# Attention kernel between two quantised feed-forward layers: first maxima moved among the last projections, minus maximum split on GpSimd and turned on VectorE

### Which function is being tuned?

```python
x = x + 0.5 * ffn(layernorm(x))                    # x: [4, 2048, 512]
x = x + attention(layernorm(x))
x = x + 0.5 * ffn(layernorm(x))

def ffn(x):                                        # int8 weights, int8 activations
    x_scale = max(absmax(x, row), 1e-6) / 127
    x_q = clip(round(x / x_scale), -128, 127)
    return (x_q @ weight_q.T) * x_scale * weight_scale + bias

def attention(x):                                  # 16 heads of 32, f32
    q, k, v = heads(x @ Wq.T + bq), heads(x @ Wk.T + bk), heads(x @ Wv.T + bv)
    q, k = rope(q), rope(k)
    return merge(softmax(q @ k.T / sqrt(32)) @ v) @ Wo.T + bo
```

### What does the change do?

- The last key units (of tiles 14, 15 and, moved, 11) and then the value units of the last five tiles end phase one. Each unit has three thirds of four matmuls, and after each third TensorE makes one slot of maxima (beside some of the late key units in part two or none): all 16 of head 0 and the first six of head 1, which before ran partly after the last unit and at the start of phase two.
- The minus maximum is split into its two parts by GpSimd (on 128 x 8 elements, between two of its adds), and turned by a 32 x 32 block transposition of VectorE. No TensorE transposition and no bank of the maxima is used for it. Four transfers write the rows, not two.
- In the quantisation ScalarE's second pass is gone: TensorE transposes the rounded f32 values, and the copy out of the bank takes the rounding constant off and makes bf16.
- The scaling of the second norm moves from VectorE to ScalarE; the first two tiles of x are loaded first; the bf16 identity is gone; the square root's table is loaded at the start; the q, k weights are split one piece per step.
- The high and low parts of the output weight are made at the end of phase one; the eight adds of the output bias to x1 move from the end of phase one into GpSimd's work in heads 1 to 8. The reciprocals of a head's sums are spread over four pairs of tiles.

```diff
-    act.wait_ge(rounded, g + 1)
-    act.activation(xq[:, g % 2, :], xn[:, g % 2, :], ACT.Identity, bias=-ROUND).then_inc(quantised, 1)
-
-
-def transpose_xq(pe, g, xq, bank, id_bf, quantised, t1):
...
+def transpose_rounded(pe, g, xn, bank, id_f, rounded, t1):
+    pe.wait_ge(rounded, g + 1)
     for c in range(KC):
-        mm = pe.transpose(bank[:, c * P:(c + 1) * P], xq[:, g % 2, c * P:(c + 1) * P], id_bf[:])
+        mm = pe.transpose(bank[:, c * P:(c + 1) * P], xn[:, g % 2, c * P:(c + 1) * P], id_f[:])
     mm.then_inc(t1, 1)
 
 
 def copy_xqT(act, g, bank, xqT, t1, ffn, xqT_done):
+
     wait(act, ffn, g - 1)
     act.wait_ge(t1, g + 1)
-    act.activation(xqT[:, g % 2], bank.rearrange("p (c q) -> p c q", c=KC),
-                   ACT.Copy).then_inc(xqT_done, 1)
+    act.activation(xqT[:, g % 2], bank.rearrange("p (c q) -> p c q", c=KC), ACT.Identity,
+                   bias=-ROUND).then_inc(xqT_done, 1)
...
+def minus_maximum(dve, h, nm, mx, done):
+    dve.tensor_reduce(nm[:, h % 2, :], mx[:, h % 2], AX.X, ALU.max, negate=True).then_inc(done, 1)
+
+
+def split_minus_maximum(pool, h, made, nm, m_parts, done, split, turned):
+
+    hi, lo = m_parts[:, 0:NQ].bitcast(F32R), m_parts[:, NQ:2 * NQ].bitcast(F32R)
+    pool.wait_ge(done, made + 1)
+    wait(pool, turned, made)
+    pool.tensor_copy(hi, nm[:, h % 2, :]).then_inc(split, 1)
+    pool.wait_ge(split, 2 * made + 1)
+    pool.tensor_tensor(lo, nm[:, h % 2, :], hi, ALU.subtract).then_inc(split, 1)
+
+
+def turn_minus_maximum(dve, made, m_parts, m_turned, split, turned, row):
+    wait(dve, row, 16 * N_ROWS * made)
+    dve.wait_ge(split, 2 * made + 2)
+    dve.transpose(m_turned[:], m_parts[:]).then_inc(turned, 1)
+
+
+def load_rows_of_minus_max(sp, made, q_rows, m_turned, turned, row):
+
+    sp.wait_ge(turned, made + 1)
+    rows = q_rows[ROWS:ROWS + 2, :].bitcast(F32).rearrange("n (r q) -> n r q", r=NQ)
+    for b in range(N_ROWS):
+        part = slice(b * SQUARE, (b + 1) * SQUARE)
+        sp.dma_start(rows[:, :, part], m_turned[b * SQUARE:b * SQUARE + 2 * NQ, :]).then_inc(row, 16)
...
+LATE_QK = N1 - 2
 
 
 def has_qk(g):
@@ -200,12 +232,13 @@
 
 
     steps = {}
+    late = LATE_QK + LO + 2
     for g in range(N1):
         if has_qk(g):
-            lag = LO + TPC if g < OWN // P else LO + 2
-            steps.setdefault(g + lag, []).extend([(g, 0), (g, 1)])
+            at = late + 2 if g == LATE_QK - TPC + 1 else g + LO + TPC if g < N3 else g + LO + 2
+            steps.setdefault(at, []).extend([(g, 0), (g, 1)])
     for g in range(N1):
-        at = g + LO + 1 if g < N3 else N1 + LO - 2 + (g - N3) // 2 if g < N3 + 3 else LAST_K + g - N3 - 2
+        at = g + LO + 1 if g < N3 else g + LO + TPC + 1 if g < N3 + 3 else late + 3 + g - N3 - 3
...
-        return PIECES[2 * (t - 2):2 * (t - 1)] if t >= 2 else []
+        return PIECES[2 * (t - 2):2 * (t - 1)] if t in (2, 3) else PIECES[t:t + 1] if t >= 4 else []
 
 
     FIRST_SLOTS = [2 * q + half for half in range(2) for q in range(NQ)]
-    FIRST_IN_STEP = {STEPS - 1 - n: (SLOTS - 4 - 2 * n, SLOTS - 3 - 2 * n) for n in range(SLOTS // 2 - 1)}
-    FIRST_AT_END = (SLOTS - 2, SLOTS - 1)
+    LATE_K, LATE_V = [(LATE_QK + 1, n) for n in range(2)], [(g, 2) for g in range(LATE_QK - TPC + 1, N1)]
+    BESIDE_LATE_K = [((), (), (0,)), ((), (1,), ()), ((2,), (), (3,)), ((), (4,), ()), ((5,), (), (6,))]
+    LATE_UNITS = [(LATE_QK, 1), *LATE_K, *[(LATE_QK - TPC + 1, n) for n in range(2)]]
+    FIRST_BESIDE = dict(zip(LATE_UNITS, BESIDE_LATE_K))
+    FIRST_BESIDE.update({u: tuple((SLOTS // 2 - 1 + 3 * v + n,) for n in range(3)) for v, u in enumerate(LATE_V)})
+    LATE = STEP_OF[LATE_QK, 0]
...
+            if r == len(ROTATED) - 2:
+
+                sp.wait_ge(unit, units_of_chunks(range(CHUNKS), (0, 1)))
+                load_rows(sp, d, 1, *first_rows[1], rows_loaded[1])
+                sp.dma_start(wo_raw[:], d["woT"].rearrange("(c p) n -> p c n", p=P)).then_inc(wo_loaded, 16)
+
+        load_rows_of_minus_max(sp, 0, first_rows[0][0], m_turned, m_turn, m_row)
...
+            h, slot = (0, FIRST_SLOTS[n]) if n < SLOTS else (1, n - SLOTS)
+            maximum(dve, h, slot, scores_bank(n), mx, a_used)
+            if n == SLOTS - 1:
+                dve.wait_ge(a_used, SLOTS)
+                minus_maximum(dve, 0, nm, mx, nm_done)
+            if n == SLOTS:
+                turn_minus_maximum(dve, 0, m_parts, m_turned, m_split, m_turn, m_row)
...
+                dve.wait_ge(y_scaled, 2 * gy + 1)
+                dve.tensor_scalar(statistic(sm, gy, 25), statistic(sm, gy, 22), statistic(sm, gy, 24), -1.0,
+                                  ALU.mult, ALU.mult).then_inc(y_scaled, 1)
             for g, n in units:
+                early, later, last = FIRST_BESIDE.get((g, n), ((), (), ()))
+                for m in (*early, *later):
+                    first_maximum(m)
                 if n == 1:
                     evacuate_rope(g, 1)
                 elif n == 2:
                     evacuate_v(g)
-            if t == 2:
+                elif t >= LATE:
+                    evacuate_rope(g, 0)
+                for m in last:
+                    first_maximum(m)
+            if t == 1:
+                dve.wait_ge(small_loaded, 16 * 2)
+                dve.tensor_scalar(hb[:], hb[:], 0.5, None, ALU.mult).then_inc(ready, 1)
                 dve.wait_ge(ffn_loaded, 16 * 2)
                 dve.tensor_copy(wf[:], w_int).then_inc(ready, 1)
-            for n in FIRST_IN_STEP.get(t, ()):
-                first_maximum(n)
-        for n in FIRST_AT_END:
-            first_maximum(n)
-        dve.wait_ge(a_used, SLOTS)
-        dve.tensor_reduce(nm[:, 0, :], mx[:, 0], AX.X, ALU.max, negate=True).then_inc(nm_done, 1)
-        dve.wait_ge(nm_done, 1)
+        dve.wait_ge(a_used, SLOTS + AHEAD)
...
+        act.activation(statistic(sm, STATS - 1, 30), statistic(sm, STATS - 1, 31), ACT.Sqrt).then_inc(root_ready, 1)
...
+                act.wait_ge(y_scaled, 2 * g + 2)
+                act.activation(y[:], x_of(g), ACT.Identity, bias=statistic(sm, g, 25),
+                               scale=statistic(sm, g, 24)).then_inc(y_done, 1)
...
+        act.wait_ge(roped, 2 * len(ROTATED))
+        act.wait_ge(wo_loaded, 16)
+        act.activation(wo_hi[:], wo_raw[:], ACT.Copy).then_inc(wo_hi_done, 1)
...
-            pool.tensor_tensor(x1_all[:, g, :], x1_all[:, g, :], bo[:], ALU.add).then_inc(x1o_done, 1)
+        pool.wait_ge(root_ready, 2)
+        split_minus_maximum(pool, 0, 0, nm, m_parts, nm_done, m_split, m_turn)
+        for b in range(2):
+            pool.wait_ge(rl_stored[b], 16 * ((len(ROTATED) + 1 - b) // 2))
+        pool.wait_ge(wo_hi_done, 1)
+        pool.wait_ge(m_split, 2)
+        pool.tensor_tensor(wo_lo[:], wo_raw[:], wo_hi[:], ALU.subtract).then_inc(wo_split, 1)
+        pool.wait_ge(wo_split, 1)
...
+                if (g, n) in FIRST_BESIDE and i % KC == KC - 1:
+                    for m_slot in FIRST_BESIDE[g, n][i // KC]:
+                        first_scores(m_slot)
...
     MAX_PAIR = (NT - AHEAD) // 2 - 1
-    TURN_PAIR, TILE_SUM_PAIR, SUM_PAIR, COPY_PAIR = 5, 1, 2, 3
-    INVERT_PAIRS, PIECES = (3, 4), 4
+    TURN_PAIR, SPLIT_ADD = MAX_PAIR + 1, 5
+    TILE_SUM_PAIR, SUM_PAIR, COPY_PAIR = 1, 2, 3
+    INVERT_PAIRS = (3, 4, 5, 6)
+    PIECES = len(INVERT_PAIRS)
     E_BANKS = 3
-    FREED_BY_SPLIT = 2 * TURN_PAIR - (NT - AHEAD) + 2
...
-        split_minus_max(0)
-        for r in range(AHEAD):
-            next_maximum(1, r)
         for h in range(H):
             for j in range(PAIRS):
-                if j == TURN_PAIR + 1 and h + 1 < H:
-                    split_minus_max(h + 1)
                 for kt in (2 * j, 2 * j + 1):
                     if slot_of(h, kt):
                         next_maximum(*slot_of(h, kt))
-                    if h > 0 and j in INVERT_PAIRS:
-                        invert_piece(h - 1, kt - 2 * INVERT_PAIRS[0])
+                    if h > 0 and j in INVERT_PAIRS and kt == 2 * j:
+                        invert_piece(h - 1, INVERT_PAIRS.index(j))
                 if j == MAX_PAIR and h + 1 < H:
-                    minus_max(h + 1)
+                    dve.wait_ge(a_used, SLOTS * (h + 1) - AHEAD)
+                    minus_maximum(dve, h + 1, nm, mx, nm_done)
+                if j == TURN_PAIR and h + 1 < H:
+                    turn_minus_maximum(dve, h, m_parts, m_turned, m_split, m_turn, m_row)
...
-        act.activation(wo_hi[:], wo_raw[:], ACT.Copy).then_inc(wo_hi_done, 1)
+        act.activation(o_out[:, 0:1], keep["id_f"][:, 0:1], ACT.Exp).then_inc(exp_table, 1)
...
+            if 1 <= h <= N3:
+                x1 = x1_all[:, h - 1, :]
+                pool.tensor_tensor(x1, x1, bo[:], ALU.add).then_inc(x1o_done, 1)
...
+                if n == SPLIT_ADD:
+                    split_minus_maximum(pool, h + 1, h, nm, m_parts, nm_done, m_split, m_turn)
...
-            wait(pe, a_used, SLOTS * (h - 1) + r - 1)
-            if r == FREED_BY_SPLIT:
```

(127 more changed lines are left out.)

55 lines of the change are left out of this document (22 added, 33 removed).

### What does the profiler show before the change?

The page is one execution under the profiler, slowest core; times in us unless marked ns, Lnnn a source line. Parts: engine busy times, 40 slices in busy tenths (PEclk is TensorE's granted clock), DMA queues, the critical chain, the costliest instruction groups (busy, mean ns, idle before and its releaser), DMA issues. The chain is left out here.

```text
span 710.7 us, 15569 instructions; the slowest of 8 cores (706.5 to 710.7 us)
## 1 busy us (share of the span) xinstructions
PE 641.8 (90%) x4687; PEld 397.3 (56%) x4696; DVE 516.1 (73%) x734; ACT 377.2 (53%) x707; POOL 524.3 (74%) x279
## 2 busy tenths in 40 slices
PE   0589999899799999999999999999999999999874
PEld 0257776678555655655555556556555555555641
DVE  3998789857767687687686776876876868547675
ACT  2663334211036665666666666666666667765333
POOL 1984778855779779788797797797987977921245
PEclk9999999999959999999999999999999999999875
DMA  8900224462660212303303213023032000000011
GB/s 240 307 20 0 100 104 151 167 216 89 184 160 6 67 29 49 75 2 76 75 4 75 47 31 75 8 70 75 3 76 68 10 8 11 1 9 10 0 46 74
DMA packets 23696, 50.11 MB, mean 71 GB/s; under 512 B 4064, under 2 KB 6880, under 8 KB 22176
## 3 DMA queue, kind: packets, MB, share of 16 engines
q1 hardware_dynamic: 23616, 49.11, 24.6%
HBM read 31.79 MB, written 14.68 MB: 65 GB/s over the span
## 5 line engine op out<-in xcount | busy, mean ns | idle before, releaser
L183 DVE TENSOR_REDUCE maxima<-banks 128x1 f32<-128x1024 f32 x240 | 282.7, 1210 | 108.0 <-PE banks L172 107.7
L864 ACT ACTIVATE p_exponentials<-banks 128x512 f32<-128x512 f32 x512 | 277.5, 595 | 148.2 <-PE banks L929 147.7
L898 POOL TENSOR_TENSOR p_exp_sums<-p_exp_sums,p_exponentials 128x1024 f32<-128x1024 f32 x120 | 281.7, 2385 | 1.6 <-ACT p_exponentials L864 0.9
L937 PE MATMUL banks<-p_exponentials,v 128*32 128x256 f32 x2048 | 137.7, 387 | 0.0
L898 POOL TENSOR_TENSOR p_exp_sums<-p_exponentials 128x1024 f32<-128x1024 f32 x30 | 70.8, 2384 | 56.9 <-ACT p_exponentials L864 56.9
L937 PEld LDWEIGHTS banks<-p_exponentials,v 128*32 128x32 f32 x2048 | 53.7, 109 | 68.2 <-issue 46.3
L929 PE MATMUL banks<-rows_of_head 98*128 98x512 f32 x256 | 89.0, 429 | 0.0
L929 PE MATMUL banks<-p_q_rows,p_k_rows 98*128 98x512 f32 x256 | 87.3, 422 | 1.8 <-ACT p_exponentials L864 1.8
L172 PE MATMUL banks<-p_k_rows,p_q_rows 96*128 96x512 f32 x256 | 72.1, 399 | 4.6 <-DVE p_minus_max_lo L776 4.6
L172 PE MATMUL banks<-rows_of_head 96*128 96x512 f32 x224 | 68.3, 424 | 5.4 <-DVE p_minus_max_lo L776 4.2
L929 PEld LDWEIGHTS banks<-p_q_rows,p_k_rows 98*128 98x128 f32 x256 | 43.2, 188 | 32.6 <-issue 27.4
(11 more groups left out here) (130 smaller groups left out, 815.8 us busy)
## 6 DMA issues: line engine op xcount, KB each, us to landing
p_k_rows<-scratch_k SPq DMA_DIRECT2D x24, 256.0 KB, 4.6
rows_of_head<-scratch_k SPq DMA_DIRECT2D x21, 256.0 KB, 4.4
scratch_k<-p_rotated_hi SPq DMA_DIRECT2D x8, 512.0 KB, 3.5
scratch_k<-p_rotated_then_lo SPq DMA_DIRECT2D x8, 512.0 KB, 3.4
p_cos_sin_cos<-in_rope SPq DMA_DIRECT2D x4, 768.0 KB, 9.2
rows_of_head<-scratch_q SPq DMA_DIRECT2D x24, 128.0 KB, 4.7
p_q_rows<-scratch_q SPq DMA_DIRECT2D x24, 128.0 KB, 4.8
x<-in_x SPq DMA_DIRECT2D x8, 256.0 KB, 12.1
```

Of the source, the lines that this page charges most:

```text
L183: dve.tensor_reduce(mx[:, h % 2, r // 2, r % 2:r % 2 + 1], scores, AX.XY, ALU.max).then_inc(used, 1)
L864: act.activation(ex[:, kt % RING, c * 512:(c + 1) * 512], p_b[:, half % E_BANKS, :], ACT.Exp, scale=SCALE).then_inc(exp_done, 1)
L898: pool.tensor_tensor(dst, first, ex[:, k % RING, :], ALU.add).then_inc(added, 1)
L937: mm = pe.matmul(p_o[c * HD:(c + 1) * HD, :], v_all[:, kt, h * HD:(h + 1) * HD], ex[:, kt % RING, c * QC:(c + 1) * QC], start=(kt == 0), s ...
```

### How fast was the old version?

| what | us or share |
|---|---|
| time, median of 3 runs | 711.39 (711.34 to 711.58) |
| profiled execution, time | 712.2 |
| its span on the slowest core | 710.7 (cores 706.5 to 710.7) |
| TensorE busy | 641.8, 90% |
| VectorE busy | 516.1, 73% |
| ScalarE busy | 377.2, 53% |
| GpSimd busy | 524.3, 74% |
| from 40 to 60 us: TensorE, VectorE busy | 17.75, 19.80 of 20 |
| from 60 to 80 us: TensorE, VectorE busy | 19.93, 14.51 of 20 |
| from 300 to 400 us: TensorE, VectorE busy | 97.79, 75.32 of 100 |
| one GpSimd add of exponentials, 128 x 1024 | 2.385 |
| mean granted TensorE clock, slowest core | 0.965 |

### Did it help?

The kernel now needs 2.8% less time.

The changed kernel is faster: by the ratio to the kernel before, 0.9715 (95% interval 0.9683 to 0.9747), it takes about 691.2 us against 711.49. Some of its executions were disturbed on one die (the plain median of all is 698.74); the ratio leaves them out. The span of its profiled execution is 687.5 us on the slowest core.

The account below looks back on a forecast made before the run. TensorE was taken to bound the kernel from about 60 us to the attention's end, VectorE before. Terms 8 + 3 + 10 + 4 + 3 - 3 = 25 us less gave 686 to 687; predicted 688 for possible hold-ups, range 678 to 701.

Parts of the forecast that it names:

- The turn: Between phase one and the attention: 14.5 us shrink to about 6 with 8 slots hidden beside units, 8 us less.
- The clock: After the turn: TensorE's granted clock holds, an even chance, giving back about 5 us; 3 us counted.
- The attention: Over 15 heads: the wait for the low part and a TensorE transposition go, up to 13 us, 10 counted.
- The wait on the normed tile: Value side of phase one: four waits, 6.0 us, fall with ScalarE making the tile; 4 us less.
- The start: Kernel's start: VectorE stands until 7.24 us for constants it doesn't need yet; 3 us less.
- The f32 transpositions: Quantisation: transposing the rounded values in f32 costs about 3 us more on TensorE.
- The rival: In 15 heads GpSimd's late split stops TensorE about 2.4 us each: 36 us back, near 722; any slowdown over 0.2%: 0.05.

### Why was the prediction right in its result, and which of its steps missed?

**Main cause.** The time fell by about 20 us, from 711.5 to 691.2, in two parts of like size. One is the attention (from a core's first exponent scores to its last sums over keys): TensorE no longer turns the minus maximum nor waits for its split. With that and the place of the reciprocals put back, the kernel took 700.9 us instead of 691.2, and its attention 449.7 us instead of 440.4 on cores whose clock did not fall there. The other part lies ahead of the first exponent scores, which start 10.4 us earlier (201.35 to 190.9, median of the cores). By the rows 7.7 of them are won at the turn between phase one and the attention, and the rest, 2.7, in phase one. Putting six slots of maxima back behind the meeting of the engines made the scores 4.7 us later; the other 3 us of the turn (two more slots, and head 0's minus maximum turned and split behind the meeting) were not tried alone. Undoing the relief of phase one (two-pass quantisation, second norm's scaling on VectorE) made them 2.8 us later, which is all that phase one had won. The part behind the attention is 1.5 us shorter; no run shows why.

- **The turn, said to save 8 us: right.** 14.5 us between the last back-to-back slot and the exponent scores were to become 6 with the work of 8 slots included. Measured 3.0 us, and 8 slots at 0.47 us beside the units make 6.8: 7.7 us saved.
- **The clock, said to give back 3 us (5 at an even chance): it gave nothing to the time.** At the turn the clock fell in four of eight cores, but the time is that of the slowest core, and one fallen core is enough. A fallen clock costs 3.7 us in the attention (444.1 against 440.4). The chance should have been that of all eight cores keeping it. Eight more matmuls on TensorE across the turn kept it at 1.00 there in all of them. The Trainium skill, "TensorE: Matmul & The Clock Gate", Part 1, says that the gate passes half or all of the clock's pulses by how busy TensorE has lately been. The runs agree: 0.50 or 1.00, and with less of a pause no fall.
- **The attention, said to save 10 of at most 13 us: the net is right, at 9.3.** It is made of two terms, and only one was foreseen. With the reciprocals in two pairs in both kernels, the attention is 449.7 us with the turn on TensorE and 437.8 without: 11.9 us. Head by head it is about 0.81 us (the pair of tiles with the turn takes 3.87 us instead of 3.06) in 12 of the 14 heads with maxima behind the turn, 1.0 and 1.2 in the other two, and nothing in the last. About 0.8 is the wait of 0.56 us and the transposition, 0.27 at full clock; the 0.37 of the prediction came from a row at the lower clock. Spreading the reciprocals over four pairs then costs 2.6 us: in the pair just behind the reduction to the minus maximum, a reciprocal of 0.54 us ahead of a maximum holds a bank of the maxima longer, and TensorE's pair grows from 3.07 to 3.27 us, in 13 heads. The Trainium skill, "VectorE: DVE Perf Modes", section "The three transpose paths", says that VectorE turns blocks of 32 x 32 and writes to SBUF, while TensorE turns a whole tile into PSUM. This fits what the change does: a turn of 0.20 us on VectorE (128 x 32), no bank of the maxima, against 0.27 to 0.37 on TensorE.
- **The wait on the normed tile, said to give 4 us: it gave about 3,** 8.6 us before and 5.6 after, now for ScalarE. With the scaling back on VectorE, and the quantisation in two passes, it was 8.3.
- **The start, said to give 3 us because VectorE would not stand for constants: this step failed.** On the median core TensorE's first transposition came at 16.0 us instead of 15.0, so the new start lost 1 us, although a ScalarE pass of 0.63 is missing ahead of it. VectorE got to its first work earlier, but then stood until 11.4 us for the scale rows and cast the feed-forward's weight (1.23 us) ahead of the first tile's normalisation, which came at 13.2 us instead of 11.5; before, the cast stood behind it. This is read from the rows; no run put the cast back. That the slowest cores show 16.30 against 16.95 comes from the kernel before, whose slowest core was also the last of its cores to start. What was won before 60 us was won by the shorter chain of every tile: on the median core the same feed-forward product starts at 59.2 us before, at 57.4 after, and at 59.6 with only the second pass and the scaling put back.
- **The f32 transpositions, said to cost 3 us: near.** No row of the kernel before gave this term. Four take 0.36 us of TensorE against 0.20, which over 16 tiles is 2.6.
- **The rival, a VectorE that stands for GpSimd's split in every head and ends near 722 us, did not come.** VectorE waited for the split once, 0.3 us, in all heads.

The predicted 688 us lies 3 us under the measured 691. The 3 us counted for the clock, which did not come, are as much; the other misses partly offset each other. Phase one as a whole, said to give 4 us net, gave 2.7, by the shorter chain and in spite of the start, and the 1.5 us behind the attention had no term. That these cancel is luck, and so the number is nearer than its terms.

### What carries over to other kernels?

Keep small serial steps off the engine that sets the time: a transposition and split that cost 0.8 us a head, seen as a wait of only 0.56, were worth 11.9 us in 14 heads. When an edit moves small work on a second engine, look at which of its long steps it now stands ahead of. Two reciprocals of 0.54 us were moved, each into a pair of tiles of its own: one cost 0.2 us a head, the other nothing. A cast of 1.23 us moved ahead of the first tile made the start later, by the rows. Undoing one edit alone misprices it if another leans on it: with only the turn put back the attention was 16.7 us longer, with the reciprocals put back too 9.3. Short waits can hide inside a row's duration with no line among the waits. Where the time is that of the slowest of eight cores, an effect that half of them escape is still paid, and two kernels are compared by the median of their cores too: the slowest cores alone had the start earlier, where most cores had it later.

### What did the runs show of the hardware?

The same pause had two outcomes: in the changed kernel core 0 stood 2.35 us at the turn and kept its clock, core 2 stood 2.36 us and fell to 0.50 for 10 us. With eight matmuls more and a pause of 0.57 us none of the eight cores fell there. Before, with waits of 1.15, 0.43, 2.09 and 0.91 us close together, all eight cores fell, core 4 for 20 us.
